# The full graph's scaling row read in by transfers, and an adjacency that carries 2 on its diagonal

**Trace summary.** How to read it: one execution, slowest core, us unless ns; L and a number is a source line. 1 busy time by engine, 2 the same in 40 slices (tenths; PEclk the granted TensorE clock), 3 DMA queues, 4 the chain that set the end, 5 groups by cost and what they waited for, 6 DMA issues and landing times.

```text
span 721.2 us, 9868 instructions
## 1 busy us (share of the span) xinstructions
PE 690.2 (96%) x3571; PEld 373.4 (52%) x3571; DVE 257.1 (36%) x689; ACT 215.5 (30%) x424; POOL 168.8 (23%) x156
## 2 busy tenths in 40 slices
PE   8999999999998989999999999988998999999998
PEld 4555564465544656544444446545454544444445
DVE  5766776033258654200000000242213135344501
ACT  4876633122116644101000002335023332122301
POOL 3999910000004326321011000013200370000000
PEclk9999999999999999999999999999999999999999
DMA  9655279999500592477455013587645596097601
GB/s 326 205 206 214 78 302 403 344 350 339 129 0 3 211 372 87 101 211 186 115 145 145 30 30 111 200 302 244 223 159 176 159 384 238 10 395 272 264 1 59
DMA packets 83910, 139.38 MB, mean 193 GB/s; under 512 B 37928, under 2 KB 63424, under 8 KB 80288
## 3 DMA queue, kind: packets, MB, share of 16 engines
q1 hardware_dynamic: 75936, 107.53, 44.6%
q0 software_dynamic: 7936, 31.34, 12.2%
HBM read 101.34 MB, written 48.00 MB: 207 GB/s over the span
## 4 chain that ended last, share of the span: by engine, by line
PE 80%; DMA 8%; DVE 5%; ACT 4%; issue 2%; POOL 1%; SPq 0%; DVEq 0%; ACTq 0%; POOLq 0%
PE ps L1872 23%; PE ps L1570 17%; PE ps L1527 7%; PE ps L1956 4%; PE ps L1460 4%; DMA big<-adjT_part 4%; PE ps L1755 4%; PE ps L1523 4%; PE ps L1686 3%; PE ps L1467 2%; PE ps L1485 2%; PE ps L1704 2%; PE ps L1556 1%; ACT mid L925 1%; DMA a_rows<-big 1%
## 5 line engine op out<-in xcount | busy, mean ns | idle before, releaser
L1872 PE MATMUL ps<-big 128*128 (+1 forms) x768 | 168.4, 382 | 2.5 <-DVE big L1364 2.5
L1570 PE MATMUL ps<-big,mid 128*128 128x512 f16 (+1 forms) x576 | 127.1, 379 | 1.6 <-DVE mid L1088 1.2
L1872 PEld LDWEIGHTS ps<-big 128*128 (+1 forms) x768 | 75.5, 98 | 93.2 <-issue 4.9
L783 ACT ACTIVATE mid<-ps 128x512 f32<-128x512 f32 (+2 forms) x49 | 27.7, 590 | 234.8 <-PE ps L1872 140.6
L1570 PEld LDWEIGHTS ps<-big,mid 128*128 128x128 f16 (+1 forms) x576 | 56.1, 98 | 68.2 <-issue 4.0
L1105 DVE SCALAR_TENSOR_TENSOR big<-ps,big 128x512 f16<-128x512 f32 x64 | 41.9, 686 | 22.5 <-ACT big L819 22.3
L1527 PE MATMUL ps<-mid 128*128 128x512 f32 x96 | 49.1, 594 | 0.0
L1485 PE MATMUL ps<-big 128*128 128x512 f16 x192 | 48.5, 397 | 0.3 <-DMA big<-adjT_part 0.3
L1467 PE MATMUL ps<-ident,ones 128*128 128x512 f16 x175 | 44.4, 394 | 3.5 <-POOL plus_s L636 2.5
L666 POOL TENSOR_TENSOR mid<-mid 128x2048 f32<-128x2048 f32 x10 | 45.3, 4532 | 0.0
L1388 DVE TENSOR_TENSOR mid<-mid 128x1024 f32<-128x1024 f32 (+1 forms) x6 | 6.8, 1136 | 105.1 <-POOL mid L686 105.1
(11 more groups left out here) (217 smaller groups left out, 811.4 us busy)
## 6 DMA issues: line engine op xcount, KB each, us to landing
big<-adjT_part SPq DMA_DIRECT2D x16, 2048.0 KB, 13.1
adjT_part<-big SPq DMA_DIRECT2D x8, 2048.0 KB, 22.2
mid<-in_adj SPq DMA_DIRECT2D x12, 1024.0 KB, 4.8
res<-in_adj SPq DMA_DIRECT2D x4, 1024.0 KB, 4.9
a1T_rows<-mid SPq DMA_DIRECT2D x8, 512.0 KB, 2.7
a_rows<-big SPq DMA_DIRECT2D x8, 512.0 KB, 3.4
x_nat<-in_x SPq DMA_DIRECT2D x4, 256.0 KB, 6.5
features<-mid SPq DMA_DIRECT2D x1, 1024.0 KB, 25.6
```

What stands on the lines that cost most here:

```text
L783: bk.read(nc.scalar.activation(dst, src, ACT.Copy, **kw), stage, i)
L1570: ins = T.matmul(ps[:, q, :], xx[:, k, :], atp[j][:, k, q * 512:(q + 1) * 512], start=start and n == 0, stop=stop and n == len(pairs) - 1, ...
L1872: ins = T.matmul(ps[:, bk.bank(f"sel0_{c}_{half}"), :], sel_b[c % 3][jb][:, k, :], sel_l[jl][:, k, half * 512:(half + 1) * 512], start=sta ...
```

**Old kernel.**

- median of 3 runs: 720.52 us
- the profiled execution, its own time: 722.92 us
- its span: 721.2 us
- busy: TensorE, VectorE, ScalarE, GpSimd: 96%, 36%, 30%, 23% of the span
- chain of waits: TensorE, transfers, VectorE, ScalarE: 80%, 8%, 5%, 4% of the span
- load of the diagonal, issue to landing: 19.1 us
- copy of the adjacency in DRAM, issue to landing: 66.1 us
- store of 1 added on the copy's diagonal, issue to landing: 4.8 us
- store of 2 on both parts' diagonals, each: 6.1 us

**Reference program.**

```python
def _L1_gnn_ref(x, adj, W, b):
    h_N = jnp.matmul(adj, x)
    h_cat = jnp.concatenate([x, h_N], axis=-1)
    return jnp.maximum(jnp.einsum('nd,od->no', h_cat, W) + b, 0.0)

def _gcn(x, A, W, b):
    Ah = A + 2.0 * jnp.eye(n, dtype=A.dtype)
    deg = Ah.sum(axis=1)
    dn = jnp.where(deg > 0, jax.lax.rsqrt(d_safe), 0.0)
    An = dn[:, None] * Ah * dn[None, :]
    return An @ (x @ W) + b

def _augment(A):
    Aa = A + I
    return Aa @ Aa * (1.0 - I)
...
x = _bn(jax.nn.relu(_gcn(x, adj, conv_w[0], conv_b[0])), ...)      # level 0
for i in range(1, DEPTH + 1):                                      # down: levels 1, 2, 3
    A2 = _augment(A)
    x, A, perm = _topk_pool(x, A2, pool_w[i - 1])                  # A2[perm][:, perm]
    ...
for i in range(DEPTH):                                             # up: levels 2, 1, 0
    ...
```

**Change tried.** The row of factors is stored to DRAM once and read into all partitions by two transfers, one ahead of `conv0` and one on the way up; the repeated rows, their diagonal blocks and the copies out are gone. The adjacency in SBUF carries 2 on its diagonal; the SAGE and the last layer take it out through their weights, `conv0` needs no correction, and SyncE writes 1 (plus the original value) on the diagonals of the stored parts ahead of the pooling and 2 after it. Cut to its core:

```diff
@@ -508,11 +507,29 @@
                     sp.dma_start(atp_dram[j][jt * P:(jt + 4) * P, :].rearrange("(t p) k -> p t k", p=P),
                                  atp[j][:, jt:jt + 4, :]).then_inc(sem("at_out"), 16)
 
+            def row_scale_in(done):
+                sp.dma_start(dn_row[0], row_scale_dram.partition_broadcast(P)).then_inc(sem(done), 16)
+
+            def on_diagonal(n):
+                for j in range(2):
+                    sp.dma_start(diagonal(atp_dram[j]), diag_parts[n - 1][:, j, :].unsqueeze(2),
+                                 allow_slow_non_contiguous=True).then_inc(sem("two_out" if n == 2 else "one_out"), 16)
+
+            sp.wait_ge(sem("row_scale"), 1)
+            sp.dma_start(row_scale_dram.rearrange("(t p o) -> p t o", p=P, o=1), row_scale[:, :].unsqueeze(2),
+                         allow_slow_non_contiguous=True).then_inc(sem("row_scale_out"), 16)
+            sp.wait_ge(sem("row_scale_out"), 16)
+            bk.wait_full(sp, "csum1")
+            row_scale_in("row_scale_in")
+
             sp.dma_start(diag_col[:, :].unsqueeze(2), diagonal(adj), allow_slow_non_contiguous=True).then_inc(sem("diag_in"), 16)
             sp.dma_start(unit_dram, adj).then_inc(sem("unit_copy"), 16)
             sp.wait_ge(sem("unit_copy"), 16)
             sp.wait_ge(sem("diag_plus"), 1)
             sp.dma_start(diagonal(unit_dram), diag_col[:, :].unsqueeze(2), allow_slow_non_contiguous=True).then_inc(sem("unit_diag"), 16)
+            sp.wait_ge(sem("at_out"), 128)
+            sp.wait_ge(sem("diag_parts"), 1)
+            on_diagonal(1)
             sp.wait_ge(sem("dny"), 1)
             sp.dma_start(dny_dram.rearrange("(t p) o -> p t o", p=P), dny[:, :].unsqueeze(2),
                          allow_slow_non_contiguous=True).then_inc(sem("dny_out"), 16)
@@ -537,7 +554,9 @@
                             bk.wait_read(sp, "kept", q)
                         sp.dma_start(y6_dram, view(mid, 16, [2 * N0], F16)).then_inc(sem("kept_out"), 16)
                     if l == 1 and c == 6:
-                        two_on_diagonal()
+                        for r in range(2):
+                            sp.wait_ge(sem(f"b_in{r}"), 32 * 4)
+                        on_diagonal(2)
                 if l == 1:
                     for half in range(2):
                         bk.wait_full(sp, f"sel0_7_{half}")
@@ -603,8 +613,9 @@
             slab_in(6)
             slab_in(7)
 
-            for q in range(4):
-                bk.wait_full(sp, "dnrow0b", q)
+            bk.wait_full(sp, "conv4", 0)
+            row_scale_in("row_scale_back")
+            bk.wait_full(sp, "dnrow3", 0)
             sp.dma_start(catw, cat_w.rearrange("(a c) o -> c a o", a=2)).then_inc(sem("catw_in"), 16)
             slab_free(sp, 7)
             for jt in (0, 4, 12):
@@ -652,7 +663,7 @@
                 if it >= 2:
                     pool.wait_ge(sem("row_used_pe"), it - 1)
                 a = ring[it % 4]
-                nc.gpsimd.tensor_tensor(dblk[:, it % 2, :], a[:, it * P:(it + 1) * P], ident[:, :], ALU.add)\
+                nc.gpsimd.tensor_tensor(dblk[:, it % 2, :], a[:, it * P:(it + 1) * P], ident_two, ALU.add)\
                     .then_inc(sem("dblk"), 1)
 
             for it in range(3):
@@ -711,6 +722,7 @@
             bk.wait_read(pool, "perm0")
             pool.wait_ge(sem("at_out"), 128)
             pool.wait_ge(sem("unit_diag"), 16)
+            pool.wait_ge(sem("one_out"), 32)
 
             def p0(c):
                 return perm[0][:, c:c + 1].bitcast(U32)
@@ -1177,6 +1183,8 @@
                 dve.wait_ge(*at("dn", l, 1))
                 if l == 0:
                     V.tensor_scalar(dny[:, :], dn[0][:, :], SY, None, ALU.mult).then_inc(sem("dny"), 1)
+                    V.tensor_scalar(row_scale[:, :], dn[0][:, :], 1.0 / (S * SY), None, ALU.mult)\
+                        .then_inc(sem("row_scale"), 1)
 
             def dn_blocks(l, stage):
 
@@ -1188,10 +1196,9 @@
                             .then_inc(sem("dn_blocks"), 1)
 
             degrees(0)
-            dn_blocks(0, "dnrow0")
 
             dve.wait_ge(sem("sagewT"), 1)
-            V.tensor_tensor(sagewT[:, 0:P], sagewT[:, 0:P], sagewT[:, P:2 * P], ALU.subtract)\
+            V.scalar_tensor_tensor(sagewT[:, 0:P], sagewT[:, P:2 * P], -2.0, sagewT[:, 0:P], ALU.mult, ALU.add)\
                 .then_inc(sem("w_diff"), 1)
             dve.wait_ge(sem("bias_in"), 16)
 
@@ -1228,7 +1235,7 @@
                     for q in range(4):
                         sl = slice(q * 512, (q + 1) * 512)
                         bk.wait_read(dve, "skip", q)
-                        bk.wait_read(dve, stage_dn, q)
+                        dve.wait_ge(sem("row_scale_back"), 16)
                         V.tensor_tensor(res0[:, sl], res0[:, sl], dn_row[0][:, sl], ALU.mult)\
                             .then_inc(sem("skip_scaled"), 1)
                 if l == 1:
@@ -1252,7 +1257,10 @@
                                             ALU.mult).then_inc(sem("rank_diag"), 1)
 
                 def scaled(q):
-                    bk.wait_read(dve, stage_dn, q)
+                    if l:
+                        bk.wait_read(dve, stage_dn, q)
+                    else:
+                        dve.wait_ge(sem(stage_dn), 16)
                     bk.wait_full(dve, f"conv{g}", q)
                     sl = slice(q * w, (q + 1) * w)
                     z = z_of(g)[:, sl]
@@ -1341,7 +1349,21 @@
                 bk.wait_full(dve, f"perm{l}")
                 bk.read(V.tensor_copy(perm[l][:, :], aux(f"perm{l}")[:, 0:TL[l + 1]]), f"perm{l}")
 
-            conv(0, "dnrow0")
+            def diagonal_parts(n):
+
+                own.did(V.tensor_scalar(diag_two[:, :], diag_col[:, :], float(n - 1), S, ALU.add, ALU.mult))
+                own.settle()
+                own.did(V.tensor_copy(diag_parts[n - 1][:, 0, :], diag_two[:, :]))
+                own.settle()
+                own.did(V.tensor_tensor(diag_parts[n - 1][:, 1, :], diag_two[:, :], diag_parts[n - 1][:, 0, :],
+                                        ALU.subtract))
+                own.settle()
+
+            dve.wait_ge(sem("diag_plus"), 1)
+            diagonal_parts(1)
+            diagonal_parts(2)
+            V.tensor_copy(diag_two[:, :], diag_col[:, :]).then_inc(sem("diag_parts"), 1)
+            conv(0, "row_scale_in")
             pooling(0)
             for q in range(4):
                 dve.wait_ge(sem("kept_hi"), 4 * q + 4)
@@ -1604,10 +1619,6 @@
                 for q in range(4):
                     for k in range(12, 15):
                         step(k, pairs, only=[q])
-                    for k in range(4 * q, 4 * q + 4):
-                        for xx in (xh, xl) if correction else ():
-                            T.matmul(ps[:, q, blk(k)], xx[:, k, :], correction[:, :],
-                                     start=False, stop=False, skip_group_check=True)
                     step(15, pairs, stop=True, only=[q])
 
             both = [(0, xh), (0, xl), (1, xh)]
@@ -1628,11 +1639,9 @@
             pe.wait_ge(sem("at_hi"), 64)
             idle_product("prod1", 0, 4)
 
-            product("prod1", x_ready(1), None, [(lambda: None, both)], hooks={
-                (0, 1): [lambda: repeat_dn(0, "dnrow0", [0]), lambda: h_transposed_chunk(1, 0),
-                         lambda: h_transposed_chunk(1, 1), lambda: repeat_dn(0, "dnrow0", [1])],
-                (0, 2): [lambda: repeat_dn(0, "dnrow0", [2]), lambda: h_transposed_chunk(1, 2),
-                         lambda: h_transposed_chunk(1, 3), lambda: repeat_dn(0, "dnrow0", [3])]})
+            product("prod1", x_ready(1), [(lambda: None, both)], hooks={
+                (0, 1): [lambda: h_transposed_chunk(1, 0), lambda: h_transposed_chunk(1, 1)],
+                (0, 2): [lambda: h_transposed_chunk(1, 2), lambda: h_transposed_chunk(1, 3)]})
 
             def dense_out(s, w1, w2):
 
```

More of the change, by code:

```diff
@@ L119, in graph_stack_kernel @@
         at_dram = {l: nc.dram_tensor(f"a{l}T_rows", [NL[l], NL[l]], F32).ap() for l in (1, 2)}
+        row_scale_dram = nc.dram_tensor("row_scale_rows", [N0], F32).ap()
         dny_dram = nc.dram_tensor("node_scale", [N0, 1], F32).ap()
@@ L222, in graph_stack_kernel @@
         ident16 = sb("ident16", [P, P], F16)
-        plus_s = sb("plus_s", [P, P], F16)
+        ident_two = view(mid, 39, [P])
         ones = sb("ones", [P, P])
@@ L250, in graph_stack_kernel @@
         vals = sb("vals", [P, 16])
+        row_scale = vals
         rank = [sb(f"rank{l}", [P, TL[l]]) for l in range(3)]
@@ L254, in graph_stack_kernel @@
         diag_two = sb("diag_two", [P, 16])
-        diag_parts = sb("diag_parts", [P, 2, 16], F16)
+        diag_parts = [sb(f"diag_parts{n}", [P, 2, 16], F16) for n in (1, 2)]
         dny_kept = sb("dny_kept", [P, 8])
@@ L269, in between @@
                     4: {0: [("rankrow", 0)], 1: [("rankrow", 1)]},
-                    5: {2 * q: [("dnrow0b", q)] for q in range(4)}}[g].get(n, [])
```

(30 more changed lines are left out.)

**Effect.** Faster: a run takes 1.3% less time than it did.

The kernel after takes 711.32 us (median of 4 runs, 709.95 to 714.64) against 721.12 us for the kernel before, run beside it (4 runs, 719.33 to 723.39). The ratio is 0.9871, with a 95% interval of 0.9843 to 0.9899. That is 1.3% or 9.3 us faster by the ratio, 9.8 us by the medians.

A forecast was written before the change was run, and what follows sets the result against it. The prediction took TensorE as the bound (96% of the span, 80% of the chain of waits). Savings of 4.4, 1.8 and 3.4 us sum to 9.6 us; with 0.5 us allowed for the broadcast, it forecast 711.4 us, range 707.5 to 716.5.

The forecast's parts named there:

- an allowance of 0.5 us: On the way up: the broadcast may share the transfer engines with the last slab, which TensorE already waits for; 0.5 us allowed.
- The first product: Product feeding the SAGE layer: repeated rows and a wait for VectorE leave two gaps, about 2.2 us each, 4.4 us together.
- The corrections of the first convolution: First convolution: eight corrections per chunk, 0.44 us, leave four chunks, 1.8 us; VectorE, about 1.9 us per chunk, does not become the bound.
- The repeated rows on the way up: Level 1 convolution on the way up: four repeated rows of 0.86 us leave the matmul stream, 3.4 us.
- The transfers: Around the adjacency copy: copy 15 to 20 us later, added diagonal stores about 12 us, within 49 us before the first gather.
- The strongest way to a slower kernel: Four small strided transfers at 19.1 us each exceed the room by some 30 us, time near 741 us; chance of slower 0.06.

**Why the prediction was right, and where it missed.**

The main cause: TensorE does less on the path that sets the end. The change took eight matmuls that repeated the scaling factors, two waits for VectorE and 32 small correction matmuls out of TensorE's stream, and the stages where they stood are shorter by 9.7 us in the trace. The run that put all of them back and kept every new transfer took 721.03 us, a ratio of 1.0004 (0.9977 to 1.0032) to the kernel before. That run shows the cause. The three shares are read from the trace; the times do not show them one by one. With eight such matmuls alone put back, which wait for nothing of VectorE, the kernel already took 721.87 us (ratio 0.9990), and the kernel before without the 32 corrections alone was not faster.

That the forecast of 711.4 us lies so near the measured 711.32 us is in part luck: an allowance of 0.5 us was not needed, and a loss of some 1 us to the clock was not foreseen.

Point by point:

- **The first product, forecast 4.4 us.** The gaps between its blocks fell from 3.25 and 2.95 us to 0.87 and 0.88 us: 4.5 us. The second gap was taken to be like the first; it was 0.3 us shorter, and the transposes' own share was 0.87 and not 1.04 us on the chain. The two errors cancel.
- **The corrections of the first convolution, forecast 1.8 us.** The stage became shorter by 1.8 us, and VectorE kept pace: it still idled at least 0.65 us ahead of each chunk. Whether the end of the kernel came sooner by as much is not shown.
- **The repeated rows on the way up, forecast 3.4 us.** The stretch went from 9.68 to 6.25 us.
- **The transfers, forecast off the path.** They are. The copy of the adjacency, forecast some 15 to 20 us later, went out 20.6 us later, but it landed in 57.6 us instead of 66.1 us, so that the store behind it was only 12.1 us late. The first gather still waited for the ranking, with about 20 us to spare. The strongest way to a slower kernel (four small strided transfers of 19.1 us each) did not come about: only the store of the factors took that long, 23.0 us, and it had the large stores ahead of it. The two added stores on the diagonals landed in a median of 9.0 us. The diagonal load, taken as the model, needed 5.7 us once it had no such queue ahead. Its 19.1 us before was mostly waiting behind others.
- **0.5 us allowed for the broadcast on the way up.** The trace shows no such cost: TensorE, which had waited 0.3 us for the last slab before, did not wait for it at all.
- **What was missing: the granted clock.** The sum treated the clock as the same before and after. Mean clock was 0.9925 in the kernel before and 0.991 in the kernel after, so of about 10 us less at equal clock (an estimate from the spans and clocks of the runs), some 1 us went back. That it was small here is not something the prediction had reasons for. In partial changes it was not small: without the 32 corrections alone the kernel took 723.77 us instead of the 718.9 us that the same arithmetic gives (ratio 1.0027, 1.0005 to 1.0048). In its profiled execution the stores of the level 1 rows took 2.2 us longer than before to release the scores; TensorE sat idle for 3.7 us meanwhile and then ran at 1.2 GHz for nine microseconds, and the stretch from the scores to the next 20 matmuls was another 3.6 us longer. With 12 idle matmuls in that wait the kernel took 721.61 us, and the clock there stayed at 2.4 GHz; the longer wait for the stores remained.

The Trainium skill, in "TensorE: Matmul & The Clock Gate", section "What's actually happening", says that the gate is set "based on how busy the PE has been recently". These two runs agree at that place: 3.7 us of idle time were followed by a granted clock of 0.50, 1.6 us by 1.00.

What stays open: why the wait for these stores, and with it the clock there, comes out worse in some kernels than in others. ScalarE waited 6.0 us in the profiled execution of before, 7.0 in that of after, 8.2 without the corrections, 9.1 with the eight rows back and 8.7 without the corrections but with the 12 idle matmuls. Nor does the length of TensorE's idle time alone decide it: 2.5 us ahead of the scores left them at 1.97 us in the kernel after, while 2.3 us in a second execution of that kernel went with scores of 3.33 us, and 2.0 us in the kernel with all work back with 2.77 us. These are single executions, and no run took the stores' own queue apart. The clock term is therefore shown at the place where it arises, but not traced back to the corrections. The same wait took back what the corrections left out alone had gained before it, and that is read from single executions too.

**What to carry to other kernels.**

Where one engine is busy all along the chain of waits, count the pieces that leave its stream by the gaps on the chain, and give moved transfers the room up to their first reader; here that sum was right to within 1 us for the whole change, and wrong by almost 5 us for one part of it taken alone. Then put the removed work back and leave the rest of the change in: if the old time returns, that work was the gain. Do not add up separately timed parts of such a change, and do not size it by two profiled spans: two executions of one kernel lay 5 us apart here, half of the effect, most of it by TensorE's clock.

**What was not expected of the hardware.**

- A transfer's issue to landing was mostly queue: the load of the diagonal took 19.1 us behind 16 MB of stores and 5.7 us without them.
- After 3.7 us without work, TensorE stayed at 1.2 GHz for about nine microseconds though it was busy again almost all the time. The score matmuls there took 3.77 us in place of 1.97 us.
- The kernel with less TensorE work was not the faster one: with the 32 correction matmuls left out and nothing else changed, their stage was 1.8 us shorter in the trace, but the kernel took 723.77 us against 721.59 us, at a mean clock of 0.9876 in place of 0.9925.
